# Part of the first input projection of a segmented LSTM moved ahead of the stage boundary

## What was changed

In the token stage TensorE, having transposed chunk 7 of 0 to 8, issues the 48 matmuls of group 0 for the first 49 of its 72 segments (147 columns each), and then the transposes of chunk 8. In the scan stage the same 48 matmuls follow for the other 23 segments (69 columns each). The eight PSUM banks are allocated once and used by both stages. ScalarE, at chunk 8, copies the high part of chunk 7 before it normalises chunk 8, where it did so after. VectorE, in its iteration for chunk 8, writes the second low half of chunk 5 after that chunk's statistics, where it did so before. The transposes wait for each normalised tile, where they waited for all four, and VectorE's low part waits for its half, where it waited for both.

```diff
--- before.py
+++ after.py
@@ -51,6 +51,26 @@
 
     if value > 0:
         engine.wait_ge(semaphore, value)
+
+
+G2 = 2
+COLS = SEGMENTS * GROUP
+X_PARTS = ((1, 0), (0, 0), (0, 1))
+X_BLOCKS = [(half, pair, g) for half in range(HALVES) for pair in range(2) for g in range(G2)]
+
+X_WORK = [(*b, kc, wp, xp) for b in X_BLOCKS for kc in range(HALVES) for wp, xp in X_PARTS]
+
+
+def gate_view(bank):
+    return bank[:, 0:G2 * COLS].rearrange("p (g t k) -> p g t k", g=G2, t=GROUP)
+
+
+def x_product(pe, bank, wih, xr, work, l0, k0, segs, first):
+
+    half, pair, g, kc, wp, xp = work
+    return pe.matmul(gate_view(bank)[:, g, :, segs], wih[:, wp, kc, half * 4 + pair * 2 + g, :],
+                     xr[:, xp, kc, l0:l0 + GROUP, k0 + segs.start:k0 + segs.stop],
+                     start=(first and g == 0 and kc == 0 and (wp, xp) == X_PARTS[0]), stop=False, skip_group_check=True)
...
@@ -140,7 +160,7 @@
         wvar = sb("wvar", [P, WIDE])
         wrstd = [sb(f"wrstd{i}", [P, WIDE]) for i in range(2)]
 
-        bank = [ctx.enter_context(nc.psum_tensor(f"bank{i}", [P, 512], F32)) for i in range(8)]
+        bank = keep["bank"]
         p_tok = bank[0:2]
         p_uT, p_k, p_q, p_v, p_qT, p_c = bank[2:8]
...
@@ -513,17 +534,26 @@
             act.activation(cT[:], p_c[:, 0:P], ACT.Copy).then_inc(cT_ready, 1)
 
 
+            def rows_kept(j):
+
+                act.wait_ge(wT_psum, j + 1)
+                for h in range(HALVES):
+                    act.activation(xr_cols(0, h, j), by_segment(p_wT[j % 2][h]), ACT.Copy, scale=H_SCALE)\
+                        .then_inc(xhi_ready, 1)
+
             act.wait_ge(pad_set, 3)
             for j in range(-AHEAD, N + 1):
                 if 0 <= j < N:
 
+                    if j == N - 1:
+                        rows_kept(j - 1)
                     act.wait_ge(wshift_ready, j + 1)
                     act.wait_ge(wrstd_ready, j + 1)
                     reach(act, wT_psum, j - 1)
                     for t in range(WIDE):
-                        ins = act.activation(wun[j % 2][:, t, 0:E - 1], rows[:, j * WIDE + t, 0:E - 1], ACT.Identity,
-                                             bias=wshift[j % 2][:, t:t + 1], scale=wrstd[j % 2][:, t:t + 1])
-                    ins.then_inc(wun_ready, 1)
+                        act.activation(wun[j % 2][:, t, 0:E - 1], rows[:, j * WIDE + t, 0:E - 1], ACT.Identity,
+                                       bias=wshift[j % 2][:, t:t + 1], scale=wrstd[j % 2][:, t:t + 1])\
+                            .then_inc(wun_ready, 1)
                 k = j + AHEAD
                 if k < N:
...
@@ -534,12 +564,8 @@
                         ins = act.activation(squares[:, t, :], p_y[t // 2][:, chunk(t % 2, E)], ACT.Square,
                                              accum_out=sumsq[k % 3][:, t:t + 1])
                     ins.then_inc(sq_ready, 1)
-                if j >= 1:
-
-                    act.wait_ge(wT_psum, j)
-                    for h in range(HALVES):
-                        ins = act.activation(xr_cols(0, h, j - 1), by_segment(p_wT[(j - 1) % 2][h]), ACT.Copy, scale=H_SCALE)
-                    ins.then_inc(xhi_ready, 1)
+                if j >= 1 and j != N - 1:
+                    rows_kept(j - 1)
 
         @block.tensor
...
@@ -683,13 +709,24 @@
                     out_rows(j + AHEAD, cw, p_y, sq_ready, y_psum)
                 if j >= 1:
                     c = j - 1
-                    pe.wait_ge(wun_ready, c + 1)
                     reach(pe, xlo_ready, c - 1)
-                    for h in range(HALVES):
-                        for t in range(WIDE):
+                    for t in range(WIDE):
+                        pe.wait_ge(wun_ready, c * WIDE + t + 1)
+                        for h in range(HALVES):
                             mm = pe.transpose(p_wT[c % 2][h][:, chunk(t, P)], wun[c % 2][:, t, h * P:(h + 1) * P],
                                               ident[:])
                     mm.then_inc(wT_psum, 1)
+                    if c == N - 2:
+
+                        pe.wait_ge(sq_ready, N)
+                        pe.wait_ge(h1_ready, N)
+                        pe.wait_ge(pad_set, 3)
+                        pe.wait_ge(parts, SPLIT)
+                        pe.wait_ge(xlo_ready, 6)
+                        for work in X_WORK:
+                            half, pair = work[:2]
+                            x_product(pe, bank[half * 2 + pair], wih, xr, work, LSEG - WARM, 0, slice(0, keep["early_segs"]),
+                                      True)
 
         @block.vector
...
@@ -852,7 +889,7 @@
 
             def xlo(j, h):
 
-                dve.wait_ge(xhi_ready, j + 1)
+                dve.wait_ge(xhi_ready, j * HALVES + h + 1)
                 return dve.scalar_tensor_tensor(xr_cols(1, h, j), by_segment(p_wT[j % 2][h]), H_SCALE, xr_cols(0, h, j), ALU.mult,
                                                 ALU.subtract)
...
@@ -872,7 +909,7 @@
                     dve.wait_ge(h1_ready, j + 1)
                     for t in range(WIDE):
                         dve.bn_stats(stats[:, t, :], rows[:, j * WIDE + t, :]).then_inc(wstat_a, 1)
-                if j >= 3:
+                if j >= 3 and j != N - 1:
                     xlo(j - 3, 1).then_inc(xlo_ready, 1)
                 if j < N:
...
@@ -884,6 +921,8 @@
                     dve.tensor_scalar(wminus[j % 2][:], wmean[:, :, 0], -1.0, None, ALU.mult)
                     reach(dve, wrstd_ready, j)
                     dve.tensor_scalar(wvar[:], wmean[:, :, 1], LN_EPS, None, ALU.add).then_inc(wvar_ready, 1)
+                if j == N - 1:
+                    xlo(j - 3, 1).then_inc(xlo_ready, 1)
 
 def scan_phase(nc, keep, w_lin, b_lin, fw, bw, out, T):
...
@@ -944,15 +982,14 @@
             return rows[:, n * TILES:(n + 1) * TILES, 0:P]
 
 
-        gp = [[[ctx.enter_context(nc.psum_tensor(f"g{s}{h}{q}", [P, 512], F32)) for q in range(2)]
-               for h in range(HALVES)] for s in range(2)]
+        gp = [[[keep["bank"][s * 4 + h * 2 + q] for q in range(2)] for h in range(HALVES)] for s in range(2)]
 
         p_logit = [gp[0][0][0], gp[0][0][1], gp[0][1][0]]
         p_ones = gp[0][1][1]
         p_part = [gp[1][0][0], gp[1][0][1], gp[1][1][0], gp[1][1][1]]
 
         def gates(s, half, pair):
-            return gp[s][half][pair][:, 0:G2 * COLS].rearrange("p (g t k) -> p g t k", g=G2, t=GROUP)
+            return gate_view(gp[s][half][pair])
 
         def hid_at(half, t):
...
@@ -1140,22 +1177,17 @@
 
         @block.tensor
         def _(pe):
-            BLOCKS = [(half, pair, g) for half in range(HALVES) for pair in range(2) for g in range(G2)]
-
-            X_WORK = [(*b, kc, wp, xp) for b in BLOCKS for kc in range(HALVES) for wp, xp in PARTS]
-
-            def x_matmul(grp, half, pair, g, kc, wp, xp):
-
-                s, t0, m = grp % 2, grp * GROUP, half * 4 + pair * 2 + g
+            def x_matmul(grp, work):
+
+                half, pair = work[:2]
+                t0 = grp * GROUP
                 l0, k0 = (t0 + L - WARM, 0) if t0 < WARM else (t0 - WARM, 1)
-                return pe.matmul(gates(s, half, pair)[:, g, :, :], wih[:, wp, kc, m, :],
-                                 xr[:, xp, kc, l0:l0 + GROUP, k0:k0 + S],
-                                 start=(g == 0 and kc == 0 and (wp, xp) == PARTS[0]), stop=False,
-                                 skip_group_check=True)
+                segs = slice(EARLY_SEGS, S) if grp == 0 else slice(0, S)
+                return x_product(pe, gp[grp % 2][half][pair], wih, xr, work, l0, k0, segs, grp > 0)
 
             PER_PAIR = len(X_WORK) // 4
             for n, work in enumerate(X_WORK):
-                last = x_matmul(0, *work)
+                last = x_matmul(0, work)
                 if n % PER_PAIR == PER_PAIR - 1:
                     half, pair = work[:2]
...
@@ -1426,8 +1458,10 @@
             "xr_words": xr_words,
             "xr": xr_words[:].bitcast(F16).rearrange("p (a h l k) -> p a h l k", a=2, h=HALVES, k=COLS_X),
             "hid": sb("hid", [P, HALVES, T]),
+            "bank": [ctx.enter_context(nc.psum_tensor(f"bank{i}", [P, 512], F32)) for i in range(8)],
             "ident": sb("ident", [P, P]),
             "ones": sb("ones", [P, P]),
+            "early_segs": 1 + 6 * (512 * SEGMENTS // T),
             "wih": sb("wih", [P, 2, HALVES, 8, P], F16),
             "whh": sb("whh", [P, 2, HALVES, 8, P], F16),
             "wdiff": sb("wdiff", [P, HALVES, P]),
```

More of the change, by code:

```diff
@@ L257, in token_phase @@
         POOL_NB = NB - 1
+        STEPS = 6
+        SPLIT = 2 * HALVES * STEPS
         def chunk(c, width=CH):
@@ L351, in last_feature_out @@
                     pool.tensor_tensor(gate_bias, gate_bias, hh_bias[:], ALU.add).then_inc(bias_sum, 1)
-            STEPS = 6
-            SPLIT = 2 * HALVES * STEPS
             def split_step(n):
@@ L425, in _ @@
                     pool.wait_ge(wvar_ready, j + 1)
-                    reach(pool, wun_ready, j - 1)
```

(8 more changed lines are left out.)

## The program it belongs to

```python
h = concat(silu(x) @ W_base.T + b_base + sigmoid(x[..., None] * bases).flatten() @ W_spline.T + b_spline, txt)
n = layernorm(h)                                   # linear attention, 4 heads of 32
q, k, v = split(rmsnorm(n, g_pre) @ w_qkv)         # + 4 memory keys and values
q, k = softmax(q over features) * scale, softmax(k over tokens)
h = h + rmsnorm((k v^T)^T q @ w_out + b_out, g_out)
y = lstm(layernorm(h), W_ih, W_hh, b_ih + b_hh)    # one step per token, 4608 steps
w = argmax(y @ W_lin.T + b_lin) * y
inc = cumsum(w)
out = h + 2 * y + (inc - w) * fw_att + (inc[-1] - inc) * bw_att
```

## Where the time went without the edit

| | before |
|---|---|
| time, median of 3 runs | 674.12 us (673.94 to 683.19) |
| time of the profiled execution | 672.57 us |
| its span on the slowest core (5) | 670.4 us (cores: 665.8 to 670.4 us) |
| mean granted TensorE clock, die 0 and die 1 | 0.966 and 0.961 |
| busy: PE, DVE, ACT, POOL | 91%, 71%, 56%, 41% |
| L1182, 5712 recurrent matmuls | 205.3 us busy |
| L1151, 1920 projection matmuls | 202.6 us busy |
| first matmul of L1151, start | 259.79 us |

### Profiler output for the unedited kernel

One profiled execution on the slowest core, in us unless ns is written; L12 is line 12 of the kernel. 1 busy time (PEld: TensorE's weight loads), 2 busy tenths in 40 slices (PEclk: granted clock), 3 DMA queues, 4 the chain that ended last, 5 costly groups with the idle time before them and its releaser, 6 DMA issues.

```text
span 670.4 us, 22894 instructions; the slowest of 8 cores (665.8 to 670.4 us)
## 1 busy us (share of the span) xinstructions
PE 611.1 (91%) x9404; PEld 563.6 (84%) x9404; DVE 478.8 (71%) x1583; ACT 376.7 (56%) x1208; POOL 272.5 (41%) x440
## 2 busy tenths in 40 slices
PE   2997999998698966999999999999999999999793
PEld 1786888887486755999999999999999999999633
DVE  5668887887545993676767676777767677777794
ACT  4676887884234984454545454545454454545484
POOL 3577777776743532222222222222222222222284
PEclk9989999999689995999999999999999999999987
DMA  6510111100000000000000000000000000000005
GB/s 174 188 33 17 33 33 32 34 17 1 1 1 0 2 0 1 3 2 3 3 3 3 3 3 3 2 4 3 2 3 3 3 2 3 3 2 3 2 0 143
DMA packets 12395, 13.05 MB, mean 19 GB/s; under 512 B 1656, under 2 KB 11262, under 8 KB 12032
## 3 DMA queue, kind: packets, MB, share of 16 engines
q1 hardware_dynamic: 12288, 11.56, 6.1%
HBM read 9.20 MB, written 2.36 MB: 17 GB/s over the span
## 4 chain that ended last, share of the span: by engine, by line
PE 56%; DVE 2%; issue 1%; POOL 1%; ACT 0%; DVEq 0%; POOLq 0%; ACTq 0%
PE g L1151 27%; PE g L1182 27%; PE g L1210 1%; PE g L1216 1%; DVE w L1330 1%; DVE inc L1339 0%; POOL sums L1055 0%; POOL sums L1061 0%; DVE cpair L1276 0%; ACT incs L1115 0%; DVE inc L1335 0%; DVE cpair L1271 0%; POOL hid L966 0%; ACT sums L1120 0%; ACT gi L1079 0%
## 5 line engine op out<-in xcount | busy, mean ns | idle before, releaser
L1182 PE MATMUL g<-hop,whh 128*128 128x72 f16 x5712 | 205.3, 198 | 2.2 <-DVE hop L1281 2.2
L1151 PE MATMUL g<-xr_words,wih 128*128 128x216 f16 x1920 | 202.6, 259 | 3.2 <-PEq L75 3.2
L1182 PEld LDWEIGHTS g<-hop,whh 128*128 128x128 f16 x5712 | 200.5, 100 | 2.9 <-DVE hop L1281 2.6
L1151 PEld LDWEIGHTS g<-xr_words,wih 128*128 128x128 f16 x1920 | 175.7, 98 | 4.7 <-issue 3.6
L1079 ACT ACTIVATE gi<-g 128x144 f32<-128x144 f32 x240 | 56.7, 288 | 153.2 <-PE g L1182 148.9
L1271 DVE SCALAR_TENSOR_TENSOR cpair<-gi 128x72 f32<-128x72 f32 x240 | 49.9, 235 | 94.6 <-ACT gi L1079 94.6
L966 POOL TENSOR_TENSOR hid<-fo,tc 128x72 f32<-128x72 f32 x128 | 48.4, 399 | 148.8 <-ACT tc L1087 148.8
L1276 DVE TENSOR_TENSOR_SCAN cpair<-fo,cpair 128x144 f32<-128x144 f32 x240 | 97.4, 447 | 0.5 <-ACT fo L1082 0.5
L966 POOL TENSOR_TENSOR warm_h<-fo,tc 128x72 f32<-128x72 f32 x112 | 41.4, 387 | 128.7 <-ACT tc L1087 128.7
L1087 ACT ACTIVATE tc<-cpair 128x72 f32<-128x72 f32 x240 | 64.4, 268 | 30.9 <-DVE cpair L1276 20.9
L1082 ACT ACTIVATE fo<-g 128x144 f32<-128x144 f32 x240 | 73.6, 307 | 6.3 <-PE g L1151 0.6
(11 more groups left out here) (161 smaller groups left out, 761.9 us busy)
## 6 DMA issues: line engine op xcount, KB each, us to landing
xc<-x SPq DMA_DIRECT2D x16, 256.0 KB, 2.9
out<-inc SPq DMA_DIRECT2D x9, 256.0 KB, 2.8
xr_words<-w_ih SPq DMA_DIRECT2D x1, 1024.0 KB
xr_words<-w_hh SPq DMA_DIRECT2D x1, 1024.0 KB, 6.6
wun_both<-w_spline SPq DMA_DIRECT2D x3, 256.0 KB, 5.4
rows<-txt SPq DMA_DIRECT2D x2, 256.0 KB, 7.2
ekT_both<-w_ih SPq DMA_DIRECT2D x1, 512.0 KB
squares<-w_qkv SPq DMA_DIRECT2D x1, 384.0 KB, 6.7
```

The lines of the kernel that those rows point to most:

```text
L1151: return pe.matmul(gates(s, half, pair)[:, g, :, :], wih[:, wp, kc, m, :], xr[:, xp, kc, l0:l0 + GROUP, k0:k0 + S], start=(g == 0 and kc = ...
L1182: last = pe.matmul(gates(s, half, m // 2)[:, m % 2, k, :], whh[:, part[0], kc, half * 4 + m, :], hop[:, par, part[1], kc, :], start=False, ...
```

## A guess before measuring

The prediction took the boundary of the two stages as a serial chain, with group 0's 48 matmuls holding back the first gates. It took 1.4 us of a 1.8 us gain off: 674.1 - 1.4 = 672.7 us, range 671.2 to 675.5.

## Measured

Run time stayed within half a per cent, down by 0.49%.

| | before | after |
|---|---|---|
| time, median of 20 executions each | 674.03 us | 669.43 us |
| ratio of the undisturbed executions | | 0.9951, 95% interval 0.9936 to 0.9966 |
| mean span of the eight cores, undisturbed executions | 666.91 us (22, of a later set of 29) | 663.93 us (17 of the 20) |
| span of the slowest core in the profiled execution | 670.4 us | 668.5 us |
| mean of the eight spans in the profiled execution | 667.30 us | 664.07 us |

The change makes the kernel about 3.3 us faster (1 - 0.9951, of 672 us). Executions in which the cores of one die ran at a lower clock than the rest are left out of ratios and mean spans. The mean of the eight spans steadies the comparison.

The account below looks back on a forecast made before the run.

Parts of the forecast that it names:

- everything after, some 400 us of scan, is unchanged.: After the boundary of the two stages: the remaining some 400 us of scan were to take the same time as before.
- The net gain at the boundary: Between token and scan stage: last first gate 1.8 us earlier, of which 1.4 us was taken off the total.
- The scan was to start 2.2 us later: Scan's start: near 262 in place of 259.79, as chunk 8's transposes come behind the early matmuls.
- The 48 early matmuls: Behind chunk 7's transposes: they hold TensorE for about 5 us, if the clock rises on the way.
- The last first gate: End of step 0's first gates on ScalarE: near 265.4 in place of 267.24, 1.8 us earlier.
- 2.4 us from the scan's start to its first gate: ScalarE at the scan's start: gates wait 2.4 us for its first gate, then four of 0.3 us follow.
- The strongest way to the other side: Clock falls to 0.50 while TensorE idles some 2.5 us before the scan; about 675.3 us, held nearly as likely.
- the 48 matmuls of 69 columns: Left behind the boundary: 2.2 us together at full clock, about 5.2 us at 0.50.
- an overlap of low parts: Copies after chunk 8's transposes: 1.40 us and the low part, now overlapped, ending near 261.5.
- The base: Time of the whole kernel before, 674.1 us, from which the forecast gain of 1.4 us was taken.

## Review

### Why the prediction was right in its direction and wrong in its size

The main cause of the gain is the early matmuls, and they gain in two places of about equal size. With them alone, waits and order put back, the mean span of the cores was 663.86 us, against 663.93 with the whole change and 666.91 before; with everything but them the ratio to the kernel before was 1.0001. The forecast was a gain of 1.4 us, all of it at the boundary. In the profiled executions, counted in each core from one common instruction ahead of the last chunks, at the boundary of the stages the second recurrent step comes 1.46 us earlier, and in the tail (from the last gate of the scan to the end), 360 us later, the first products for the logits take 3.67 us in place of 5.37 in seven of eight cores, which shortens the tail by 1.31 us.

- **The step that failed: "everything after, some 400 us of scan, is unchanged."** The scan itself was: 305.51 us from step 20 to the last gate in both kernels (431.12 - 125.61 and 429.66 - 124.15). The tail was not. In the kernel before the granted clock fell to 0.50 at the first logits in all eight cores, 1.8 to 2.4 us after the last gate, when TensorE had stood idle 1.10 us in each of the last two steps and then 1.75 us. After the change one core had it. Keeping TensorE busy there in the kernel before, with matmuls whose results nobody uses, took the fall away and 1.42 us from the mean span; delaying the changed kernel's scan by 1.4 to 1.6 us near its start brought it back in six cores and made the whole equal to the kernel before (ratio 1.0). The Trainium skill, in "TensorE: Matmul & The Clock Gate", section "HAM oscillation — how this bites in real kernels", tells of matmuls that start at the lower clock after a wait of TensorE. The trace of the kernel before agrees in part: the clock was 0.54 in a window over the first logits, but they had started at 1.00 and it fell 0.1 to 0.7 us later, after several short waits and not one long one.

- **The net gain at the boundary, forecast 1.4 to 1.8 us, was 1.46 us, but two errors cancel in it, so this number came right in part by luck.** The scan was to start 2.2 us later and started 1.09 us later (60.46 - 59.37). The 48 early matmuls took 3.85 to 5.37 us, 4.36 us in the mean of the cores and not 5, because the clock rose to 1.00 while they ran, and chunk 8's transposes behind them ran at 1.00 too; from there to the scan's start the forecast held (2.6 us). The last first gate was to come 1.8 us earlier and came 3.66 us earlier (66.49 - 62.83). The forecast gave ScalarE 2.4 us from the scan's start to its first gate, but in the kernel before that gate waited for TensorE, and ScalarE was ready after 1.81 us; after the change the first gate came 1.72 us after the scan's first matmul. More than half of the 3.66 us was given back. First, 0.88 us: step 1's products stand behind group 1's 16 matmuls, which ran in part at 0.50, and began 2.17 us after the last first gate, where it had been 1.29. Then 1.32 us: GpSimd, before its first full h, waits for four small loads and works on them, and step 1's last 28 products wait for that h. With this block moved behind step 4, the stretch from step 1 to step 2 took 3.05 us in place of 4.36, as in the kernel before (3.04). The prediction had taken the gates of step 0 as the end of the chain and not looked at the next engine in it. On the loads, the trace has 1.6, 2.2, 2.4 and 2.9 us from issue to landing, the longest for the last one, of 0.5 KB.

- **The strongest way to the other side, the clock falling between chunk 8's transposes and the scan, did not come about, and its price was too high.** A fall came in seven of eight cores, but only 0.6 to 1.3 us into the scan, so the narrow matmuls ran in part at full clock (on the slowest core 50 in 2.10 us, at a mean of 0.82). There it met mostly group 1's first matmuls, 13 in 2.00 us at 0.50, and the last first gate came 62.56 to 63.68 us after the common instruction in all cores, against 66.29 to 66.81 before. The prediction gave the 48 matmuls of 69 columns 5.2 us at 0.50 (and 2.2 us at 1.00, from a window that mixes them with wider ones). Measured from start to start they take 60 ns each at 0.50 and 33 ns at 1.00, which is 2.9 and 1.6 us for all; so a fall right at the boundary would not have brought back the old time of the gates either. In all, the time at the lower clock around the boundary fell from 14.5 to 8.5 us in the mean of the cores, by the trace's record of the clock. The Trainium skill, "TensorE: Matmul & The Clock Gate", section "Terms", puts the penalty at half the time at half clock; from its rule 3.0 us would have come back, as an estimate. The 1.46 us measured are less, and in part of either time TensorE stood waiting; no run separates the two.

- **The finer waits and the new order of copies**, which the prediction gave nothing apart from an overlap of low parts, brought nothing that shows: without the early matmuls the scan started 0.12 us later than before, and the ratio was 1.0001 (0.9979 to 1.0022) over 12 executions. A first set of 8 had given 0.9958 and was not borne out, so a gain of a few tenths of a us is not excluded.

- **The base was high.** The forecast was counted from 674.12 us, a median of three; 22 undisturbed executions of that kernel in a later set lie between 670.25 and 675.99 us with a median of 672.08. Of the distance between the predicted 672.7 and the measured 669.43, some 2 us is this, and 1.3 us the tail. The range, down to 671.2, allowed for neither.

### What to carry to other kernels

When work is moved ahead of a boundary, follow the chain one engine past the first wait that it shortens: here 3.7 us at the gates became 1.5 us, because queued matmuls on TensorE (0.9 us) and a block of constants on GpSimd (1.3 us) were next, and moving that block gave the second step its 1.3 us back. A change of a few us early in a kernel can show again at its end, wherever TensorE idles for a few us before a burst of matmuls that others wait for; compare the granted clock of all cores there, and if the fall is what costs, fill the idle time with matmuls of no use rather than trust the moment. And for a metric that takes the slowest of eight cores with a scatter of several us in their start, compare points on the way from a common instruction, in all cores.

### What the runs showed of the hardware that was not expected

- The clock's fall at the end of the scan depends on when the scan ends, to within tenths of a us: a shift of 1.4 to 1.6 us put six of eight cores back into it, and the kernel without early matmuls had it in eight cores in one execution and in five in another. The time from the start of the last part of the token stage does not decide it: with the constants moved, one core had the fall with its last gate at 428.59, where the seven cores of the changed kernel that escaped had theirs at 428.92 to 430.32. What sorts these cores is the distance from the clock's last rise to the last gate. In the kernel before, both sets without early matmuls and the delayed scan, it was 366.25 to 366.90 us in all 27 cores with the fall, and in the five without it was 366.93 to 367.07 us three times, 366.08 and 375.30 us. Why these distances and not others is not shown.
- A fall costs both the matmuls that run in it and whoever waits for them: 1.70 us on the first eight matmuls (5.37 - 3.67), and 1.1 to 1.7 us on the first masked product (4.96 to 5.52 us after the last gate with it, 3.84 to 3.86 without).
- Filling the idle time cost the scan nothing: the fillers of 1.02 us in the last steps left TensorE 0.25 us of waiting in place of 1.10, and the step kept its 3.00 us (627.20 to 630.20).
